# First layer: the small pieces dealt out anew over the 16 head slots

**Profile.** One profiled execution on the slowest core, in us unless ns is written; L12 is line 12 of the kernel. 1 busy time (PEld: TensorE's weight loads), 2 busy tenths in 40 slices (PEclk: granted clock), 3 DMA queues, 4 the chain that ended last, 5 costly groups with the idle time before them and its releaser, 6 DMA issues. The chain is left out here.

```text
span 1774.9 us, 25299 instructions
## 1 busy us (share of the span) xinstructions
PE 1381.2 (78%) x8844; PEld 972.1 (55%) x8844; DVE 1051.4 (59%) x2381; ACT 806.7 (45%) x1706; POOL 340.1 (19%) x380
## 2 busy tenths in 40 slices
PE   4689888988988881899993399889789789609920
PEld 3556556656655540788882255556556556408820
DVE  5566675666666543133332267877878878516768
ACT  1255454454545640322220387777777778303300
POOL 0000100000010003355431000303203202225620
PEclk8899999999999985899996579897898897759965
DMA  4000011000001010444310121322322221028867
GB/s 158 1 6 30 19 41 32 22 28 21 31 19 40 29 43 17 142 128 132 123 41 18 35 54 42 103 72 70 102 68 68 78 67 60 26 100 268 266 203 242
DMA packets 140874, 135.07 MB, mean 76 GB/s; under 512 B 58945, under 2 KB 124934, under 8 KB 138569
## 3 DMA queue, kind: packets, MB, share of 16 engines
q1 hardware_dynamic: 125244, 88.46, 17.2%
q0 software_dynamic: 14928, 40.40, 6.8%
q10 hardware_dynamic: 576, 4.58, 0.7%
HBM read 78.89 MB, written 62.96 MB: 80 GB/s over the span
## 5 line engine op out<-in xcount | busy, mean ns | idle before, releaser
L756 DVE TENSOR_REDUCE negm<-ps 128x3 f32<-128x1113 f32 x128 | 168.2, 1314 | 79.5 <-PE ps L487 78.7
L642 ACT ACTIVATE pT<-ps 128x384 f32<-128x384 f32 x306 | 139.7, 491 | 158.1 <-PE ps L506 157.4
L1528 ACT ACTIVATE wide<-wide,negm 124x371 bf16<-124x371 bf16 x384 | 208.1, 632 | 3.4 <-DVE negm L1625 3.4
L1518 ACT CAST wide<-ps 124x372 bf16<-124x372 f32 x384 | 156.6, 492 | 56.7 <-PE ps L1363 55.6
L1625 DVE TENSOR_REDUCE negm<-wide 124x3 f32<-124x1113 bf16 x128 | 166.8, 1303 | 6.6 <-ACT wide L1518 6.5
L504 PE MATMUL ps<-wide 99*128 99x384 bf16 x384 | 131.2, 342 | 24.0 <-ACT pT L642 18.6
L484 PE MATMUL ps<-wide 96*128 96x371 bf16 x384 | 111.1, 338 | 29.3 <-DVE negm L756 28.0
L1376 PEld LDWEIGHTS ps<-cb,wide 124*124 124x124 bf16 (+1 forms) x1152 | 89.2, 154 | 54.0 <-issue 30.3
L1376 PE MATMUL ps<-cb,wide 124*124 124x124 bf16 (+1 forms) x1152 | 111.4, 246 | 8.1 <-DVE qr L1636 4.1
L379 POOL DMA_INDIRECT slots<-xg,slotu x96 | 95.8, 998 | 96.7 <-DVE slotu L1723 69.0
L1634 DVE COPY qr<-ps 124x744 bf16<-124x744 bf16 x128 | 68.8, 537 | 74.8 <-PE ps L1376 74.5
(11 more groups left out here) (303 smaller groups left out, 2881.4 us busy)
## 6 DMA issues: line engine op xcount, KB each, us to landing
wide<-parts SPq DMA_DIRECT2D x23, 640.0 KB, 4.8
wide<-w_expert SPq DMA_DIRECT2D x32, 384.0 KB, 3.9
slots<-cin SPq DMA_DIRECT2D x8, 1060.0 KB, 5.3
big<-slots SPq DMA_DIRECT2D x32, 265.0 KB, 4.4
parts<-zero SPq DMA_DIRECT2D x32, 256.0 KB
raw<-qkv_flat SPq DMA_DIRECT2D x24, 184.5 KB
halves<-xg SPq DMA_DIRECT2D x8, 512.0 KB
parts<-zero SPq DMA_DIRECT2D x32, 115.0 KB
```

Source lines behind the costliest of these rows:

```text
L642: act.activation(probs0[x % PROBS][:, t, :], ps[:, 3 + c % 2, 0:SP], ACT.Exp, scale=SCALE).then_inc(s_exp, 1)
L756: dve.tensor_reduce(negm[:, :, h], ps[:, 0:3, 0:S], AX, ALU.max, negate=True).then_inc(s_max, 1)
L1518: act.copy(rounded[:, x % 2, j, :], ps[0:HP, SCORED[j], 0:HQ]).then_inc(s_rnd, 1)
L1528: act.activation(probs[:, x % 2, j, 0:S], rounded[:, x % 2, j, 0:S], ACT.Exp, bias=negm[0:HP, j, x % H:x % H + 1], scale=1.0).then_inc(s_e ...
```

**Starting point.**

| What | Value |
|---|---|
| time, median of 3 | 1773.35 us |
| the profiled execution's own time | 1776.7 us, span 1774.9 us |
| PE busy | 1381.2 us (78%) |
| VectorE (DVE) busy | 1051.4 us (59%) |
| ScalarE (ACT) busy | 806.7 us (45%) |
| L756, row maxima of the first layer | 128 times, 1314 ns each, first at 60.9 us, last at 635.9 us |
| L770, outputs of four heads | 32 times, first at 103.7 us, last at 656.3 us |
| L484, PE, first product of a head's scores | 384 times, 338 ns each |
| L872 and L801, DVE, one low part and its repeat | 940 ns and 349 ns each |
| mean granted TensorE clock, whole span | 0.866 |

**Reference program.**

```python
h = relu(windows_of_5(x) @ W + b)                    # x: (8, 375, 128) -> h: (8, 371, 256), f32
h = gamma * (h - running_mean) * rsqrt(running_var + 1e-5) + beta
a = layernorm(h)
q, k, v = split(a @ w_qkv)                           # 16 heads of 16 channels each
q, k = q * cos + rotate_half(q) * sin, k * cos + rotate_half(k) * sin
scores = q @ k.T * 16 ** -0.5                        # per head; masked so that only some pairs attend
h = h + (softmax(scores) @ v) @ w_out
y = layernorm(h)
h = h + layernorm(gelu(y @ W1[argmax(y @ W_router)] + b1) @ Wo + bo + y)   # one of 4 experts per token
# second layer: attention with a depthwise convolution, then 4 of 32 experts; not touched
```

**Change tried.** Pieces move to other slots of the step, so that fewer fall together; nothing is computed differently. The convolution of a sequence goes from slot 9, in two pieces, to slots 2, 3 and 6 in three pieces of one tile each. Its results are therefore written while an older sequence still needs its buffer, and a fourth buffer takes the place of three (`hin`, which the second layer uses later). The four projections of queries and keys with their rotary products go from slots 13 and 14, two each, to slots 13, 14, 15 and slot 0 of the next step, one each. On VectorE the subtraction that makes the rest goes from slot 3 to slots 3 and 4, the two repeats from slot 3 to slot 4, the low parts from slot 5 to slots 5 and 6, the second normalization's statistics from slot 5 to slot 7 and its last part from slot 7 to slot 8; the affine step goes to slot 9, its transposes before the router to slot 9 and the router to slot 10. On the DMA queue of SyncE the load of the next input comes first in a step, and the clearing of the slots table comes earlier.

```diff
         hids = [hid] + [v1f[:, 4 * SP + i * NT * C:4 * SP + (i + 1) * NT * C].rearrange("p (t n) -> p t n", t=NT)
-                        for i in range(2)]
+                        for i in range(2)] + [hin[:, :, :]]
...
-        SMALL = {1: (("v0", 1), ("v1", 1)), 2: (("o0", -1), ("o1", -1)), 3: (("o2", -1),),
-                 4: (("a0", -1), ("a1", -1)), 5: (("p0", -1), ("p1", -1)), 8: (("x0", -1), ("x1", -1)),
-                 9: (("lg", -1), ("c0", 2), ("c1", 2)), 11: (("cnt", -1),), 12: (("tr0", 2), ("tr1", 2)),
-                 13: (("q0", 2), ("q1", 2)), 14: (("k0", 2), ("k1", 2))}
+        SMALL = {0: (("k1", 1),), 1: (("v0", 1), ("v1", 1)), 2: (("o0", -1), ("o1", -1), ("c0", 2)),
+                 3: (("o2", -1), ("c1", 2)), 4: (("a0", -1), ("a1", -1)), 5: (("p0", -1), ("p1", -1)),
+                 6: (("c2", 2),), 9: (("x0", -1), ("x1", -1)), 10: (("lg", -1),), 11: (("cnt", -1),),
+                 12: (("tr0", 2), ("tr1", 2)), 13: (("q0", 2),), 14: (("q1", 2),), 15: (("k0", 2),)}
...
-                at[f"c{i}"] = (s_cb, 2 * seq + i + 1)
...
+                at[f"c{t}"] = (s_cb, NT * seq + t + 1)
...
+                    if here(m) and m:
+                        sp.wait_ge(s_cb, NT * m)
+                        sp.dma_start(xT[:, 0:T_IN], x_t[m, :, :]).then_inc(s_xt, 16)
...
+                    if here(step):
+                        if step == 0:
+                            sp.wait_ge(s_blank, 2)
+                        a = SLOTS // P // NB
+                        sp.dma_start(slots[step * a * P:(step + 1) * a * P, :].rearrange("(a p) n -> p a n", p=P),
+                                     blank[:, :].unsqueeze(1).to_broadcast([P, a, ROW])).then_inc(s_slots, 16)
...
+                def convolve(m, t):
+                    n = spare_bank(m, f"c{t}")
+                    for c in range(CTX):
+                        mm = pe.matmul(spare(n)[:, 0:C], xT[:, t * P + c:t * P + c + P],
+                                       w_tok[:, c, :], start=(c == 0), stop=(c == CTX - 1))
...
+                    if slot == 0 and here(q):
+                        project(q, "k1", xnT, w_qkv0, (2,), C, 2 * C)
                     if slot == 1 and here(q):
                         project(q, "v0", xnT, w_qkv0, (0, 1), 2 * C, 3 * C)
                         project(q, "v1", xnT, w_qkv0, (2,), 2 * C, 3 * C)
...
+                    if slot in (2, 3, 6) and here(m):
+                        if slot == 2 and m:
+                            pe.wait_ge(s_xt, 16 * m)
+                        elif slot == 2:
+                            pe.wait_ge(s_front, 32)
+                            pe.wait_ge(s_pad, 1)
+                        convolve(m, (2, 3, 6).index(slot))
...
-                    if slot == 8 and here(r):
+                    if slot == 9 and here(r):
...
-                    if slot == 9 and here(r):
+                    if slot == 10 and here(r):
                         pe.wait_ge(s_xc, KC * (r + 1))
                         project(r, "lg", late_T, w_router, range(NT), 0, E0)
-                    if slot == 9 and here(m):
-                        if m:
-                            pe.wait_ge(s_xt, 16 * m)
-                        else:
-                            pe.wait_ge(s_front, 32)
-                            pe.wait_ge(s_pad, 1)
-                        convolve(m, "c0", (0, 1))
-                        convolve(m, "c1", (2,))
...
-                    if slot in (13, 14) and here(m):
+                    if slot == 13 and here(m):
                         pe.wait_ge(s_tc, KC * (m + 1))
-                        s = slot - 13
-                        project(m, "qk"[s] + "0", xnT, w_qkv0, (0, 1), s * C, (s + 1) * C)
-                        project(m, "qk"[s] + "1", xnT, w_qkv0, (2,), s * C, (s + 1) * C)
+                        project(m, "q0", xnT, w_qkv0, (0, 1), 0, C)
+                    if slot == 14 and here(m):
+                        project(m, "q1", xnT, w_qkv0, (2,), 0, C)
+                    if slot == 15 and here(m):
+                        project(m, "k0", xnT, w_qkv0, (0, 1), C, 2 * C)
...
-                    if slot == 4 and here(q):
-                        for s in range(2):
+                    if slot in (4, 5) and here(q):
+                        for s in (slot - 4,):
...
+                def rope(m, s, i):
+                    lo, hi = ((0, 2), (2, 3))[i]
...
+                    if i == 1:
+                        dve.wait_ge(s_rp, 12 * m + 6 * (s + 1))
+                        dve.tensor_tensor(qr[:, s, :, :], rc[:, s, :, :], rs[:, s, :, :], ALU.add).then_inc(s_qr, 1)
...
-                    if slot == 3 and here(q):
-                        for s in range(2):
-                            dve.wait_ge(s_hi, 2 * q + 1 + s)
-                            dve.tensor_tensor(rest[s], heads[s], big[:, s, :, 0, :], ALU.subtract).then_inc(s_r1, 1)
+                    if slot in (3, 4) and here(q):
+                        s = slot - 3
+                        dve.wait_ge(s_hi, 2 * q + 1 + s)
+                        dve.tensor_tensor(rest[s], heads[s], big[:, s, :, 0, :], ALU.subtract).then_inc(s_r1, 1)
+                    if slot == 4 and here(q):
                         for s in range(2):
                             repeat(s, 0, (slice(1, 3), slice(3, 6, 2))[s], 2)
+                    if slot in (2, 3, 6) and here(m):
+                        t = (2, 3, 6).index(slot)
+                        n = made(m, f"c{t}")
+                        dve.tensor_tensor(hids[m % 4][:, t, :], spare(n)[:, 0:C], vector("L0_tok_b"), ALU.add
+                                          ).then_inc(s_cb, 1)
                     if slot == 5 and here(r):
                         if r:
                             dve.wait_ge(s_half, 32 * r)
                         for i, (lo, hi) in enumerate(((0, 2), (2, 3))):
                             n = made(r, f"p{i}")
-                            dve.tensor_tensor(xg0[:, lo:hi, C:2 * C], hids[r % 3][:, lo:hi, :],
+                            dve.tensor_tensor(xg0[:, lo:hi, C:2 * C], hids[r % 4][:, lo:hi, :],
                                               spare(n)[:, 0:(hi - lo) * C].rearrange("p (t n) -> p t n", n=C), ALU.add
                                               ).then_inc(s_res, 1)
+                    if slot in (5, 6) and here(q):
+                        s = slot - 5
+                        dve.wait_ge(s_mid, 2 * q + 1 + s)
+                        mid, low = ((3, 5), (1, 2))[s]
+                        dve.tensor_tensor(big[:, s, :, low, :], rest[s], big[:, s, :, mid, :], ALU.subtract
+                                          ).then_inc(s_lo, 1)
+                        repeat(s, mid, slice(4, 5), 1)
+                    if slot == 7 and here(r):
                         dve.wait_ge(s_res, 2 * (r + 1))
                         statistics(xg0[:, :, C:2 * C], r, stat3, mv3, s_st1, s_mv1)
-                    if slot == 5 and here(q):
-                        for s in range(2):
-                            dve.wait_ge(s_mid, 2 * q + 1 + s)
-                            mid, low = ((3, 5), (1, 2))[s]
-                            dve.tensor_tensor(big[:, s, :, low, :], rest[s], big[:, s, :, mid, :], ALU.subtract
-                                              ).then_inc(s_lo, 1)
-                            repeat(s, mid, slice(4, 5), 1)
-                    if slot == 7 and here(r):
+                    if slot == 8 and here(r):
                         dve.wait_ge(s_rs1, r + 1)
                         for t in range(NT):
                             dve.tensor_scalar(xg0[:, t, 0:C], xg0[:, t, C:2 * C], mv3[:, t, 0:1], rstd3[:, t:t + 1],
                                               ALU.subtract, ALU.mult).then_inc(s_xn1, 1)
-                    if slot == 9 and here(r):
-                        route(r)
                     if slot == 9 and here(m):
-                        for i, (lo, hi) in enumerate(((0, 2), (2, 3))):
-                            n = made(m, f"c{i}")
-                            dve.tensor_tensor(hids[m % 3][:, lo:hi, :],
-                                              spare(n)[:, 0:(hi - lo) * C].rearrange("p (t n) -> p t n", n=C),
-                                              vector("L0_tok_b").unsqueeze(1).to_broadcast([P, hi - lo, C]), ALU.add
-                                              ).then_inc(s_cb, 1)
-                    if slot == 10 and here(m):
-                        mine = hids[m % 3]
-                        dve.wait_ge(s_cb, 2 * (m + 1))
+                        mine = hids[m % 4]
+                        dve.wait_ge(s_cb, NT * (m + 1))
                         dve.scalar_tensor_tensor(mine, mine, 0.0, over_tiles(affine[:, 0, :]), ALU.max, ALU.mult
                                                  ).then_inc(s_aff, 1)
                         dve.wait_ge(s_aff, 2 * m + 1)
                         dve.tensor_tensor(mine, mine, over_tiles(affine[:, 1, :]), ALU.add).then_inc(s_aff, 1)
```

(39 more changed lines are left out.)

**Predicted.** TensorE was taken to bound the first layer's steady steps; 3.2 us of maxima waits plus 3.2 us of clock, halved to about 2.8 us in each of 8 steps, gave 22 us: 1751 us, range 1734 to 1769 us.

**After the run.** Change in run time: -3.3%.

The changed kernel took 1715.79 us, the median of 4 runs (1713.49 to 1720.39), against 1774.86 us beside it: a ratio of 0.9668, with a 95% interval of 0.9648 to 0.9688.

What follows compares the result with a forecast made beforehand.

Steps and rivals of the forecast that it cites:

- The direction: Whole kernel: faster by over 0.2%, chance 0.85; within 0.2%, 0.06; slower by over 0.2%, 0.09.
- the mechanism: First layer's steady steps: VectorE's small pieces stand ahead of the row maxima, so TensorE waits and its clock is lowered.
- counting half: Each steady step: only half of 6.4 us counted because of new crowding in slot 2, leaving about 2.8 us.
- the waits for the maxima: First layer's steady steps: TensorE waits 15.9 us for row maxima in five steps, counted as 3.2 us a step.
- the lowered clock: First layer's steady steps: granted clock 0.95, counted as 0.05 x 65.00 = 3.2 us a step.
- new crowding: Slot 2: three pieces share two banks and convolution waits for a division, an estimated 0.4 us a step.
- Waits taken to stay: First layer's steady steps: TensorE's waits for exponentials, 10.4 us in five steps, were to stay mostly.
- The place: Slot 5: some 2.4 us of VectorE's work removed, nearly all 2.68 us of idleness; slots 3, 9, 13, 14 thinned likewise.
- The start: Kernel start: second sequence's convolution fills the wait for the first one's splitting, perhaps one or two us more, left out.
- The step length: First layer's step from 383 to 456 us: TensorE taken as busy 65.00 of 73 us.

**Why the prediction was wrong.**

The direction and the mechanism were right, the size was not: 22 us were forecast, 59 us were measured, and the range ended at 1734 us against 1715.79 us.

- **Main cause of the gain.** Small pieces stood bunched in some slots of the step, where VectorE has to finish its own ahead of the row maxima that TensorE's next scores wait for. With the bunches dealt out, up to the first layer's last output copy TensorE's waits for the maxima fell from 28.0 to 4.9 us, all its idleness from 100.9 to 63.9 us, and its busy time for the same 4271 matmuls from 555.4 to 533.3 us, at a mean granted clock of 0.97 instead of 0.94: 37.0 and 22.1 us, together the 59.1 us by which that copy comes earlier. That VectorE's order costs, and a run of matmuls as such does not, is shown by two runs. With only the affine step of the convolution (two VectorE instructions of 0.95 us) moved one slot later, behind the router and ahead of statistics and maxima, the kernel took 1731.97 us, some 13 us more than the changed one, and TensorE waited 2.04 us before the scores there. With all 15 matmuls of the convolution in one burst in slot 7, it took 1710.26 us and was faster still. The engines are independent processors, as the Trainium skill has it ("Trainium Architecture — The Big Picture", What this means for kernel authors), and a matmul on TensorE does not hold up VectorE unless a semaphore stands between them. The trace of the burst agrees: VectorE took the statistics, for 1.07 us from 299.49 us on, while the burst ran from 298.66 to 305.30 us.
- **The failed step: counting half.** The prediction counted 3.2 us a step for the waits for the maxima and 3.2 us for the lowered clock, and then halved the 6.4 us for fear of new crowding, which gave 2.8 us in each of 8 steps. Much more than half came in: the waits gave 23.1 us, 2.9 us a step, and the clock some 17 us, 2.2 us a step (an estimate: the missing part of the clock, 0.06 before and 0.03 after, times the busy times above). These 40 us alone would have given 1733 us, just below the range, where half of the sum gave 1751 us. The other 19 us are shorter waits for other things, 13.9 us, and busy time that the mean clock does not explain, some 5 us; neither was a term of the sum. No row called for the half: the feared wait of the convolution for a division in slot 2 was 0.5 us in the step looked at, about what had been estimated for it (0.4 us), and no other line of that step's waits is new.
- **Waits taken to stay.** It said that the waits for exponentials would mostly stay. On the line with most of them they fell from 18.6 to 10.5 us up to the last output copy, 8.1 of those 13.9 us. Why they fell was not tried by itself.
- **The place.** It put the gain mainly in slot 5, and the rows of the kernel before bear this out for the steady steps. Each of them waits 2.68 us there, and the low clock of these five steps begins in that wait or within 0.5 us behind it: in a middle one the granted clock is 1.00 up to it and 0.58 in the 7.73 us from it to the end of the step, where TensorE is busy 4.94 us. With half of that for the clock, 2.5 us, an estimate, slot 5 cost 5.2 of that step's 77.46 us; in two of the five steps the clock is 0.76 in some 7.0 us, and 0.24 x 7.0 = 1.7 us for it make 4.4 us. A step became 7.4 to 7.7 us shorter. Much of the rest lies where two projections with their rotary products stood in slots 13 and 14 each: with them put back the kernel took 1736.72 us and lost 18 us, 2.1 to 2.5 us a step.
- **Why putting slot 5 back cost little.** With VectorE's pieces of slots 3 to 7 alone put back, the kernel lost only some 10 us (1726.46 us). The third tile of the convolution (2.32 us) ran on TensorE during what had been its wait, which came to 1.06 us, and the steady step behind it had a clock of 1.00. With convolution and rotary products put back instead, the new order of VectorE was still worth 15 us against the kernel before (1760.69 us), though that kernel had a wait of 2.04 us in slot 10 which the kernel before has not. The two figures differ by less than their uncertainty of 5 to 7 us.
- **The start.** It named one or two us for the start and left them out. The first output copy came at 96.8 and not 103.7 us, 6.9 of the 59 us, with a granted clock of 0.91 instead of 0.85 up to it.
- **The step length.** It took 73 us for a step, from a window that was cut by hand; a whole step has 77.46 us. Reading from slot 8 to slot 8 would have shown 8.81 us of idleness, and 3.3 us of waits for the maxima instead of 3.2 us.

Still open: what the convolution cost in its old place. Put back into slot 9, with its affine step in slot 10, it made the kernel take 1744.62 us, a loss of 25 us; but there it met the router and its transposes, which the change had moved into the same slots. Some 13 us of the loss are the affine step's place behind the router, and the convolution's first matmul waited 0.7 us a step for the copy of the transposes; the kernel before has neither wait, and the convolution beside the router's old place was not tried. Open too is how the loss by the rotary products divides between two projections at once on TensorE and 3 us of products on VectorE. The convolution in slot 7 gained 9 us on the changed kernel: its first output copy comes 10.3 us earlier and its last 10.4 us, so the gain lies in the start, and why was not looked into.

TensorE busy for 68.65 of 77.46 us looked like a bound that left at most 8.81 us, and 4.5 to 5.5 us of that were recovered. The Trainium skill warns ("Perfetto Trace Analysis", Identifying the Most-Contended Engine) that matmul busy time is not a good measure of how close a kernel is to its limit, because pipelined instructions look smaller in a trace. This case's trace gives busy time another reason to be no fixed bound, for the most part the clock: nearly the same matmuls were busy 68.65 us at a granted clock of 0.96 and 65.41 us at 1.00.

**What to carry to other kernels.**

In a software pipeline whose engines each run a fixed order, add up for every slot what stands ahead of the instruction that another engine waits for, and deal out those sums first; a long run of independent matmuls was harmless here, where the maxima that TensorE needed next were already taken. Count with a wait the low clock that begins at it, where the trace shows one: in a middle step of the kernel before the two were of like size, 2.68 us and an estimate of 2.5 us. Where many waits are below a microsecond, measure one whole period from a mark to the same mark and take all idleness in it as the most that can be gained beside the clock, then discount only what a row shows to stay. And ask of a run with one part put back whether it restores the old neighbours too: three of the runs here met neighbours that the kernel before did not have.

**What was not expected of the hardware.**

- A wait well under 3 us went with a fall of the clock, but not every time. In all six steady steps of before with the wait of 2.68 us, matmuls of the scores shortly behind it took 0.52 us instead of 0.32 us; the very first one took 0.47 us in three of them and still 0.32 us in the other three. In the kernel with the convolution back in slot 9, the clock fell within about 1 us of the end of the wait of 2.04 us, or during it, in three steps of five and stayed at 1.00 in two. Behind the waits of 1.06 us in the kernel with VectorE's pieces back it stayed at 1.00 in five steps of five. And the changed kernel has a fall at 256.5 us with no wait over 0.64 us in the 12 us ahead of it. A granted clock of 1.00 is the level of 2.4 GHz, and a lower mean has stretches at 1.2 GHz in it.
- A burst of f32 products, 6.64 us in one row, was followed by no wait of TensorE, and the granted clock of its step was 1.00.
